# Attention: subtractions and a sum from VectorE to GpSimd, and a new stage order on every queue

## The chip, the cores and the metric
The kernel runs on one core of a Trainium2 chip. The metric is the device time of one execution in microseconds (us); it is judged on the median of several executions. Engines: PE is TensorE (matmul), DVE is VectorE, ACT is ScalarE, POOL is GpSimd, SP issues the DMAs.

## The reference
One decoder layer on x (16 batches of 128 tokens, width 256) and ctx_512 (16 x 128 x 64). Three blocks, each followed by a residual sum and a layer norm:

```
x = layernorm(x + self_attention(x))      # 16 query heads of 16, ONE key/value head, causal
x = layernorm(x + cross_attention(x, ctx, ctx))  # 32 query heads of 8, 8 key/value heads, no mask
x = layernorm(x + moe(x))                 # 8 experts, top 2 per token, plus a base MLP for all
```

Everything is float32. The kernel keeps that accuracy by splitting an operand into a rounded high part and the remainder (low = value - high), and multiplying high by high, high by low and low by high.

## The kernel before, in words
There are two blocks. `attention` does both attentions and also prepares data for the second block: it splits the expert weights into high and low halves and writes them back to DRAM. `experts` does the routing and the MLPs; the change does not touch it. The attention block ends at about 389 us of the span.

In `attention` one **batch** of 128 tokens is the unit of work, and a batch goes through some 25 stages. Names that begin with `s_` are self-attention, with `c_` cross-attention, with `x2_` the hand-over to the experts, with `w_` the split of the expert weights (one sixteenth per batch). The stages of one batch lie on all engines: PE multiplies, DVE takes maxima and subtracts, ACT copies, rounds and exponentiates, POOL does sums with both inputs in SBUF, SP loads and stores.

Five tables set the order: `PE_ORDER`, `ACT_ORDER`, `DVE_ORDER`, `POOL_ORDER`, `SP_ORDER`. An entry is (stage, unit, delta). `run` (line 307) walks the table once per **step** and issues, in step s, the entry's stage for batch s + delta. So one step holds stages of several batches, each at another point of its way, and a whole step does one batch's worth of work. An engine works its queue strictly in this order: an instruction that waits for a semaphore holds everything behind it. There is no barrier between steps, so the engines need not be in the same step at the same time.

The stages that matter here, in the order of a batch: `load_xT` on SP loads the transposed input; `s_split` rounds it on ACT (L456) and subtracts on POOL (L397); `s_qkv` multiplies; `s_bias` adds on DVE (L607); `s_rows` rounds on ACT and subtracts on DVE (L612, L614); `s_turn` transposes on PE and is copied out by ACT (L478); `s_max`, `s_shift`, `s_main`, `s_exp`, `s_sum`, `s_out` make the softmax and the weighted sum; `s_proj` and `s_res` project (L801 to L803) and add the residual (L684); a layer norm ends in `s_ln` (L736), which writes x1. `c_rows` splits x1 for cross-attention (ACT L541, DVE L747), then `c_turn`, `c_max`, `c_shift`, `c_main`, `c_exp`, `c_sum`, `c_out` follow; `c_res` (L783) adds x1, a second norm ends in `c_ln` (L787), and `x2_turn`, `x2_logit` hand over. Apart from this run `c_keys` (ACT rounds, DVE subtracts in L742, POOL spreads the keys in L428) and the weights: `load_w`, `w_high` on ACT (L560), `w_low` in three thirds on DVE (L757), `store_w`.

Score tiles go through a ring of 2 slots in PSUM, small results through a ring of 3, so PE may write a tile only when DVE or ACT has read the one that lay there.

Of the kernel before, what the change touches and what calls it, by code (L numbers as in the profile page):

```python
# [18 lines left out]
P = 128  # L19
# [32 lines left out]


PE_ORDER = [
    ("s_proj", 0, 1), ("c_max", 2, 0), ("s_main", 0, 2), ("s_turn", 0, 3), ("c_max", 3, 0), ("s_res", 0, 1), ("s_main", 1, 2),
    ("c_shift", 0, 0), ("s_max", 0, 3), ("c_sum", 1, -1), ("c_main", 0, 0), ("c_out", 0, -1), ("s_sum", 0, 2), ("c_main", 1, 0),
    ("s_max", 1, 3), ("c_turn", 0, 1), ("s_qkv", 0, 4), ("c_main", 2, 0), ("s_shift", 0, 3), ("c_max", 0, 1), ("x2_logit", 0, -3),
    ("s_out", 0, 2), ("c_main", 3, 0), ("x2_turn", 0, -2), ("c_max", 1, 1), ("c_sum", 0, 0),
]
# [6 lines left out]
DVE_ORDER = [
    ("w_low", 2, 0), ("s_den", 0, 1), ("s_out", 0, 1), ("c_max", 1, 0), ("s_rows", 0, 3), ("s_proj", 0, 1), ("c_max", 2, 0),
    ("c_stats", 0, -2), ("c_keys", 0, 1), ("c_aggr", 0, -2), ("c_max", 3, 0), ("s_res", 0, 1), ("s_turn", 0, 3), ("s_stats", 0, 1),
    ("c_newton", 0, -2), ("s_aggr", 0, 1), ("c_shift", 0, 0), ("s_newton", 0, 1), ("c_newton", 1, -2), ("s_newton", 1, 1),
    ("c_newton", 2, -2), ("s_newton", 2, 1), ("s_max", 0, 3), ("s_ln", 0, 1), ("c_ln", 0, -2), ("c_den", 0, -1), ("w_low", 0, 1),  # L70
    ("c_out", 0, -1), ("c_rows", 0, 1), ("w_low", 1, 1), ("s_max", 1, 3), ("c_res", 0, -1), ("s_bias", 0, 4), ("s_shift", 0, 3),
    ("c_max", 0, 1),
]
# [142 lines left out]
def attention(nc, x, xT, ctx, ctxT, wqkvT, bqkv, woT, bo, consts, stream, ident, eps, base_gu, base_down,  # L216
# [3 lines left out]
    with ExitStack() as scope:  # L220
# [160 lines left out]
        @block.gpsimd  # L381
        def _(pool):

            for p in range(2):
                pool.memset(v_s[p][:], 0.0)
                zero = pool.memset(v_c[p][:], 0.0)
            zero.then_inc(sem["values_set"], 1)
            pool.wait_ge(sem["values_set"], 1)
            for p in range(2):
                pool.memset(v_s[p][:, HD:HD + 1], 1.0)  # L390
                one = pool.memset(value_places(v_c[p])[:, :, :, XD:XD + 1], 1.0)
            one.then_inc(sem["values_set"], 1)
            def s_split(seq, unit):

                p = seq.odd
                wait(pool, sem["xT_hi_set"], seq)
                pool.tensor_tensor(xT_lo[p][:], xT_in[p][:], f32(xT_hi[p][:]), ALU.subtract).then_inc(sem["xT_split"], 1)  # L397
                if seq.i is None and seq.off == 0:
                    pool.wait_ge(sem["w_hi"], 2)
                    pool.tensor_tensor(wo_lo[:], raw_wo[:], f32(wo_hi[:]), ALU.subtract).then_inc(sem["wo_split"], 1)  # L400

            def split_base(seq, unit):

                k = seq.off - 1
                if k == 0:
                    pool.wait_ge(base_loaded, 48)
                if k in (0, 1):
                    pool.tensor_copy(base_hi[:, k, :], raw_base[:, k, :]).then_inc(sem["base_high"], 1)
                    pool.wait_ge(sem["base_high"], k + 1)
                    pool.tensor_tensor(base_lo[:, k, :], raw_base[:, k, :], f32(base_hi[:, k, :]), ALU.subtract).then_inc(base_split, 1)  # L410

            def bias(seq, unit):

                p = seq.odd
                wait_loaded(pool, x_loaded, seq)
                if seq.i is None and seq.off == 0:
# [168 lines left out]
        def _(dve):  # L585
# [158 lines left out]
            def c_rows(seq, unit):  # L744
                wait(dve, sem["c_rows_hi"], seq)
                for a in range(2):
                    ins = dve.tensor_tensor(  # L747
                        rows_c[:, 4 * a:4 * a + 4, 32:64].rearrange("p g (j d) -> p g j d", j=4),
                        x1[seq.off % UNROLL][:, P * a:P * a + P].rearrange("p (j g d) -> p g j d", j=4, g=4),
                        f32(rows_c[:, 4 * a:4 * a + 4, 0:32]).rearrange("p g (j d) -> p g j d", j=4), ALU.subtract)  # L750
                ins.then_inc(sem["c_rows_lo"], 1)

            def w_low(seq, third):
                p, n = seq.odd, HALF // 3
                if third == 0:
                    wait(dve, sem["w_high"], seq, 2)
                dve.tensor_tensor(halves[p][:, 1, n * third:n * third + n], raw_w[p][:, n * third:n * third + n],  # L757
                                  f32(halves[p][:, 0, n * third:n * third + n]), ALU.subtract).then_inc(sem["w_low"], 1)
# [20 lines left out]
            def c_res(seq, unit):
                wait(dve, sem["c_ctx"], seq)  # L780
                wait(dve, sem["x1_set"], seq)
                wait(dve, sem["x2_set"], seq.back(2))
                dve.tensor_tensor(pre2[seq.odd][:], ctx_c[:], x1[seq.off % UNROLL][:], ALU.add).then_inc(sem["c_res"], 1)  # L783
# [8 lines left out]
            run(dve, DVE_ORDER, dict(s_bias=s_bias, s_rows=s_rows, s_turn=s_turn, s_max=s_max, s_shift=s_shift, s_out=s_out,
                                     s_proj=s_proj, s_res=s_res, s_ln=s_ln, c_keys=c_keys, c_rows=c_rows, c_max=c_max,
                                     c_shift=c_shift, c_out=c_out, c_res=c_res, c_ln=c_ln, s_den=s_den, c_den=c_den, s_stats=s_stats,
                                     c_stats=c_stats, s_aggr=s_aggr, c_aggr=c_aggr, s_newton=s_newton, c_newton=c_newton, w_low=w_low))
# [894 lines left out]
```

## Time and profile before

| | us |
|---|---|
| median of 3 executions (698.84 to 703.6) | 703.19 |
| span of the profiled execution, first to last instruction | 696.4 |
| attention block, from the start to the last hand-over | 389 |
| PE / DVE / ACT / POOL busy over the span | 580.7 / 446.6 / 314.9 / 142.6 |

No own time is given for the profiled execution beside its span; the span lies 2.4 us below the fastest of the three executions and 6.8 us below their median. Busy shares over the whole span mix two blocks with different limits. In the rows below, a line begins with the start in us and the duration, or with a stretch of the span; an engine's name with a q means its queue (SPq issues a DMA); the square bracket at the end of a row is the idle time of the engine ahead of it and what ended it.

### The profile page before, as it was taken

Reading aid. Unit: us, or ns where it says so; the run is one execution under the profiler, and the core shown is the slowest. Engines: PE = TensorE matmul, PEld = TensorE weight load, DVE = VectorE, ACT = ScalarE, POOL = GpSimd, SP = SyncE. Lnnn points to the kernel's source line nnn. Section 1 sums busy time; section 2 is a strip of 40 time slices with the busy share of each in tenths; the row PEclk is TensorE's granted clock in tenths of the full one; section 3 lists DMA queues with packets and bytes.
Section 4 is the critical chain, followed back from the end, with each engine's and each line's share of the span. In section 5 each row is a group of like instructions: output and inputs, shape, how many; then the busy total and the mean of one; then the engine's idle time right before and its main releaser. Section 6 shows DMA issues by size and latency. Waiting matters only on the chain. (4 is left out here: it accounts for less than half of the span.)

```text
span 696.4 us, 10895 instructions
## 1 busy us (share of the span) xinstructions
PE 580.7 (83%) x3224; PEld 415.8 (60%) x3251; DVE 446.6 (64%) x988; ACT 314.9 (45%) x673; POOL 142.6 (20%) x159
## 2 busy tenths in 40 slices
PE   2767877976798778889876698999999999999982
PEld 2444544554555455555433476888878787887872
DVE  4688677966887779879884583344433443344396
ACT  2447566664766566768753311223223222323214
POOL 2511111011011110111110002134334333432100
PEclk9999898988989899999998699999999999999997
DMA  8113444124413442244432690015446544111523
GB/s 266 37 63 107 149 160 167 62 105 168 151 41 143 167 166 99 88 148 160 166 116 90 210 354 30 9 53 170 167 168 223 187 145 174 42 55 30 168 74 121
DMA packets 54438, 90.44 MB, mean 130 GB/s; under 512 B 6284, under 2 KB 25231, under 8 KB 54384
## 3 DMA queue, kind: packets, MB, share of 16 engines
q1 hardware_dynamic: 50640, 80.43, 33.2%
q0 software_dynamic: 3744, 9.31, 4.2%
q8 instruction: 30, 0.49, 0.3%
q14 instruction: 24, 0.20, 0.1%
HBM read 56.18 MB, written 34.47 MB: 130 GB/s over the span
## 5 line engine op out<-in xcount | busy, mean ns | idle before, releaser
L485 ACT ACTIVATE prob<-scores 128x1024 f32<-128x1024 f32 x96 | 97.9, 1020 | 16.3 <-PE scores L938 11.4
L1174 ACT ACTIVATE silu<-inner 128x512 f32<-128x512 f32 x55 | 32.9, 598 | 152.1 <-PE inner L1556 110.6
L1334 DVE TENSOR_TENSOR hT<-hiddenT,hT 128x512 fp32r<-128x512 f32 x39 | 27.0, 691 | 87.9 <-ACT hT L1180 87.9
L631 DVE TENSOR_REDUCE max_c<-scores 128x8 f32<-128x1024 f32 x64 | 77.6, 1212 | 5.6 <-PE scores L928 5.2
L1551 PE MATMUL inner<-weights,sT_hi 128*128 x156 | 68.7, 440 | 0.5 <-issue 0.3
L1140 POOL DMA_INDIRECT chosen_y<-lane_hot,to_row x39 | 40.0, 1026 | 133.1 <-DVE lane_hot L1349 133.1
L419 POOL TENSOR_TENSOR x_bias<-x_in,b_o 128x256 f32<-128x256 f32 x16 | 11.6, 726 | 257.6 <-DMA x_in<-in_x 257.6
L1552 PE MATMUL inner<-weights,sT_hi 128*128 x156 | 61.5, 394 | 0.0
L928 PE MATMUL scores<-k_c,q_c 96*128 96x512 f32 x128 | 45.3, 435 | 17.2 <-DVE max_c L631 17.2
L1134 POOL DMA_INDIRECT rows<-x,from_row x39 | 38.2, 979 | 83.6 <-DVE from_row L1316 72.0
L938 PE MATMUL scores<-q_c,k_c 128*128 128x512 f32 x128 | 46.0, 441 | 6.3 <-ACT prob L485 5.7
L1556 PE MATMUL inner<-weights,sT_lo 128*128 x156 | 49.1, 396 | 0.0
L631 DVE TENSOR_REDUCE max_s<-scores 128x8 f32<-128x1024 f32 x32 | 39.1, 1223 | 8.1 <-PE scores L838 8.1
L801 PE MATMUL misc<-wo_hi,ctxT_hi 128*128 128x256 f32 x32 | 13.0, 408 | 36.9 <-ACT q_s L478 36.9
L862 PE MATMUL scores<-q_s,k_s 128*128 128x512 f32 x64 | 42.8, 726 | 0.3 <-DVE max_c L631 0.3
L1586 PE MATMUL y<-weights,hT 128*128 x156 | 42.3, 304 | 0.5 <-ACT hT L1180 0.5
L838 PE MATMUL scores<-k_s,q_s 96*128 96x256 f32 x128 | 40.7, 434 | 0.0
L938 PEld LDWEIGHTS scores<-q_c,k_c 128*128 128x128 f32 x128 | 19.8, 192 | 34.4 <-issue 23.1
L1587 PE MATMUL y<-weights,hT 128*128 x156 | 39.1, 282 | 0.0
L951 PE MATMUL sums<-prob,v_c 128*32 128x512 f32 x256 | 36.8, 652 | 0.0
L1186 ACT CAST sT_hi<-turned 128x256 fp32r<-128x256 f32 x39 | 14.5, 372 | 45.6 <-PE turned L1572 45.6
L428 POOL TENSOR_TENSOR k_c<-k_split,cst 96x512 fp32r<-96x512 f32 x32 | 32.6, 1040 | 12.1 <-DVE k_split L742 12.1
(218 smaller groups left out, 1392.5 us busy)
## 6 DMA issues: line engine op xcount, KB each, us to landing
split_w<-halves SPq DMA_DIRECT2D x32, 768.0 KB, 5.7
weights<-split_w SPq DMA_DIRECT2D x8, 3072.0 KB, 13.7
raw_w<-in_expert_w SPq DMA_DIRECT2D x16, 768.0 KB, 4.6
weights<-chosen_y SPq DMA_DIRECT2D x8, 512.0 KB, 8.5
xT_in<-in_xT SPq DMA_DIRECT2D x16, 128.0 KB, 4.6
x_in<-in_x SPq DMA_DIRECT2D x16, 128.0 KB, 3.6
x<-stream SPq DMA_DIRECT2D x16, 128.0 KB, 4.5
ctxT_in<-in_ctxT SPq DMA_DIRECT2D x16, 96.0 KB, 4.0
```

What stands on the lines that cost most here:

```text
L485: act.activation(prob[:, m, :], scores[:, n, :], ACT.Exp, scale=scale).then_inc(sem[exped], 1)
L631: dve.tensor_reduce(out_[:, 8 * unit:8 * unit + 8], scores[:, n, :].rearrange("p (h k) -> p h k", k=S), AX.X, ALU.max).then_inc(sem[read], 1)
L838: mm = pe.matmul(scores[:, n, at + 256 * v:at + 256 * v + 256], q_s[p][0:96, 4 * unit + 2 * bank + v, :], k_s[p][0:96], start=False, stop= ...
L862: mm = pe.matmul(scores[:, n, at:at + 512], k_s[p][:, b, :], q_s[p][:, 4 * bank:4 * bank + 4, :], start=False, stop=True)
L928: mm = pe.matmul(scores[:, n, 512 * v:512 * v + 512], q_c[p][0:96, 2 * unit + v, :], k_c[p][0:96, unit // 2], start=True, stop=True)
L938: mm = pe.matmul(scores[:, n, 512 * v:512 * v + 512], k_c[p][:, a, 2 * (unit % 2) + v, :], q_c[p][:, 4 * a:4 * a + 4, :], start=True, stop ...
L1140: pool.indirect_dma_start(out=shared, out_offset=bass.IndirectOffsetOnAxis(ap=to_row[:, j:j + 1], axis=0), in_=y_rows[j % 3], in_offset=No ...
L1551: pe.matmul(into, sT_hi[j % 2][:, k, :], w(0, k), start=(k == 0), stop=False)
L1552: pe.matmul(into, sT_hi[j % 2][:, k, :], w(1, k), start=False, stop=False)
L1556: mm = pe.matmul(into, sT_lo[j % 2][:, k, :], w(0, k), start=False, stop=(k == 1))
L1586: pe.matmul(into, hT[:, j % 2, 0, P * c:P * c + P], w(0, c), start=(c == 0), stop=False)
L1587: pe.matmul(into, hT[:, j % 2, 0, P * c:P * c + P], w(1, c), start=False, stop=False)
```

## The change
Four DVE stages move to POOL: `s_rows` (the low part of the queries and keys), `c_rows` (the low part of x1), `w_low` (the low part of the expert weights) and `c_res` (the sum of cross-attention and x1). Their bodies are the same, with `pool.` for `dve.`. The subtraction of `c_keys` stays on DVE. All five order tables are new; the other stages and their waits are as before.

```diff
+            def s_rows(seq, unit):
+                wait(pool, sem["s_rows_hi"], seq)
+                pool.tensor_tensor(rows_s[:, 0:8, 32:64], qkv[:, 0:D].rearrange("p (n c) -> p n c", c=32),
+                                   f32(rows_s[:, 0:8, 0:32]), ALU.subtract)
...
+            def c_rows(seq, unit):
+                wait(pool, sem["c_rows_hi"], seq)
...
+            def c_res(seq, unit):
+                wait(pool, sem["c_ctx"], seq)
...
+                pool.tensor_tensor(pre2[seq.odd][:], ctx_c[:], x1[seq.off % UNROLL][:], ALU.add).then_inc(sem["c_res"], 1)
+            def w_low(seq, third):
...
+                    wait(pool, sem["w_high"], seq, 2)
+                pool.tensor_tensor(halves[p][:, 1, n * third:n * third + n], raw_w[p][:, n * third:n * third + n],
+                                   f32(halves[p][:, 0, n * third:n * third + n]), ALU.subtract).then_inc(sem["w_low"], 1)
...
 SP_ORDER = [
-    ("load_xT", 0, 4), ("load_ctx", 0, 2), ("load_base", 0, 2), ("load_x", 0, 2), ("store_w", 0, 0), ("load_w", 0, 3),
-    ("store_x2", 0, -2),
+    ("load_xT", 0, 4), ("store_x2", 0, -6), ("load_base", 0, 0), ("load_w", 0, 2), ("load_x", 0, 2), ("load_ctx", 0, 1),
+    ("store_w", 0, 0),
 ]
```

**SP's queue**, one step in the middle of the attention; `raw_w` is the load of expert weights, `split_w` their store, `xT_in` the load of the transposed input. Before:

```order
L363 DMA raw_w<-in_expert_w 128x1536 [waits w_low]
L374 DMA x<-stream 128x256 [waits x2_set]
L337 DMA xT_in<-in_xT 128x2x128 [waits xT_split]
L351 DMA ctxT_in<-in_ctxT 96x2x128 [waits ctx_v_set,ctx_k_lo]
L352 DMA ctx_in<-in_ctx 128x64
L345 DMA x_in<-in_x 128x256 [waits x_biased]
L369 DMA split_w<-halves 128x3x512 [waits w_low]
```

In the change:

```order
L338 DMA xT_in<-in_xT 128x2x128 [waits xT_split]
L375 DMA x<-stream 128x256 [waits x2_set]
L364 DMA raw_w<-in_expert_w 128x1536 [waits w_low]
L346 DMA x_in<-in_x 128x256 [waits x_biased]
L352 DMA ctxT_in<-in_ctxT 96x2x128 [waits ctx_v_set,ctx_k_lo]
L353 DMA ctx_in<-in_ctx 128x64
L370 DMA split_w<-halves 128x3x512 [waits w_low]
```

The load of xT stood right behind the load of weights, which waits for `w_low`; now the load of weights comes behind it, and ahead of it stands the store of the step before, behind the loads of ctx. SP loads xT for batch s + 4 as before, but ACT's `s_split` takes batch s + 3 in its step s, where it took s + 4.

**The moved stages.** Before, on DVE, behind the second layer norm of a step (`rden_c`, `ctx_c` are `c_out`; `halves` is `w_low`; `pre` is `c_res`):

```order
L764 RECIPROCAL rden_c<-misc 128x32
L757 TENSOR_TENSOR halves<-raw_w,halves 128x512
L773 TENSOR_TENSOR ctx_c<-misc,rden_c 128x4x4x8 x2
L747 TENSOR_TENSOR rows_c<-x_1,rows_c 128x4x32 x2
L757 TENSOR_TENSOR halves<-raw_w,halves 128x512
L631 TENSOR_REDUCE max_s<-scores 128x8
L783 TENSOR_TENSOR pre_1<-ctx_c,x_3 128x256
```

In the change, on POOL, one step:

```order
L429 TENSOR_TENSOR k_c<-k_split,cst 96x512 [waits c_main_full,ctx_k_lo]
L429 TENSOR_TENSOR k_c<-k_split,cst 96x512
L437 TENSOR_TENSOR rows_s<-qkv,rows_s 128x8x32 [waits s_rows_hi]
L439 TENSOR_TENSOR rows_s<-qkv,rows_s 128x32
L457 TENSOR_TENSOR pre_1<-ctx_c,x_1 128x256 [waits x1_set,c_ctx]
L420 TENSOR_TENSOR x_bias<-x_in,b_o 128x256 [waits s_res_read,x_loaded0]
L463 TENSOR_TENSOR halves<-raw_w,halves 128x512 [waits w_high]
L398 TENSOR_TENSOR xT_lo<-xT_in,xT_hi 128x256 [waits xT_hi_set]
L447 TENSOR_TENSOR rows_c<-x_0,rows_c 128x4x32 [waits c_rows_hi]
L447 TENSOR_TENSOR rows_c<-x_0,rows_c 128x4x32
```

Two more thirds of `w_low` close POOL's step. It has thirteen instructions per step where it had four, and the first of them, `k_c`, waits until PE has finished the last `c_main` of the batch two before (`c_main_full`).

## Rows read from the trace of the kernel before

**Rows 1.** Busy time by stretch; each stretch runs from one x1 write to the next.
```profile
core 0: us, PE busy (x) PEld busy (x) DVE busy (x) ACT busy (x) POOL busy (x), PEclk, DMA share, GB/s
150.22:174.48 24.26, 18.86 (x107) 11.66 (x107) 18.08 (x42) 14.54 (x34) 3.40 (x4) 0.86 0.35 121
...
285.26:306.11 20.85, 16.81 (x100) 10.10 (x94) 17.91 (x42) 13.10 (x30) 3.40 (x4) 0.92 0.41 140
306.11:325.48 19.37, 18.17 (x119) 11.02 (x121) 18.00 (x43) 15.44 (x34) 2.74 (x3) 1.00 0.40 142
```

**Rows 2.** Timeline, all engines, one turn of the wait for xT.
```profile
250.08 0.68 DVE L757 TENSOR_TENSOR halves<-raw_w,halves 128x512 fp32r<-128x512 f32 x1
...
250.79 0.35 SPq L363 DMA_DIRECT2D raw_w<-in_expert_w  x1
...
251.66 0.43 SPq L337 DMA_DIRECT2D xT_in<-in_xT  x1
...
256.28 0.40 ACT L456 CAST xT_hi<-xT_in 128x256 fp32r<-128x256 f32 x1 [3.22 <-DMA xT_in<-in_xT]
...
258.22 0.55 PE L801 MATMUL misc<-wo_hi,ctxT_hi 128*128 128x256 f32 x1 [2.89 <-ACT q_s L478]
...
259.88 0.42 DVE L684 TENSOR_TENSOR pre<-misc,x_bias 128x256 f32<-128x256 f32 x1 [3.19 <-PE misc L803]
```

**Rows 3.** Waits, 100 to 340 us: total, times, longest.
```profile
ACT xT_hi L456 <- DMA xT_in<-in_xT: 32.2, 9, 4.8
```

**Rows 4.** Timeline, PE: one matmul of `s_main` after the stop and far from one.
```profile
259.73 0.99 PE L862 MATMUL scores<-q_s,k_s 128*128 128x512 f32 x1
...
338.02 0.58 PE L862 MATMUL scores<-q_s,k_s 128*128 128x512 f32 x1
```

**Rows 5.** Timeline, PE: two neighbours with no wait between them.
```profile
311.86 0.71 PE L928 MATMUL scores<-k_c,q_c 96*128 96x512 f32 x2
...
312.40 0.51 PE L970 MATMUL misc<-gate,xT 128*128 128x8 f32 x4
```

**Rows 6.** Groups by form, DVE, 0 to 400 us: the stages that move.
```profile
L757 DVE TENSOR_TENSOR halves<-raw_w,halves 128x512 fp32r<-128x512 f32 x48 | 32.0, 666 | 0.0
...
L747 DVE TENSOR_TENSOR rows_c<-x,rows_c 128x128 fp32r<-128x128 f32 x32 | 7.8, 283 | 0.8 <-ACT rows_c L541 0.7
...
L783 DVE TENSOR_TENSOR pre<-ctx_c,x 128x256 f32<-128x256 f32 x16 | 6.7, 416 | 0.1
L612 DVE TENSOR_TENSOR rows_s<-qkv,rows_s 128x256 fp32r<-128x256 f32 x16 | 6.7, 416 | 1.1 <-ACT v_s L471 1.0
```

**Rows 7.** Groups by form, POOL, whole span.
```profile
L428 POOL TENSOR_TENSOR k_c<-k_split,cst 96x512 fp32r<-96x512 f32 x32 | 32.6, 1040 | 12.1 <-DVE k_split L742 12.1
...
L419 POOL TENSOR_TENSOR x_bias<-x_in,b_o 128x256 f32<-128x256 f32 x16 | 11.6, 726 | 257.6 <-DMA x_in<-in_x 257.6
...
L400 POOL TENSOR_TENSOR wo_lo<-raw_wo,wo_hi 128x512 fp32r<-128x512 f32 x1 | 1.3, 1284 | 1.7 <-ACT wo_hi L459 1.7
```

**Rows 8.** Timeline, DVE and POOL side by side in a first step.
```profile
34.37 0.73 POOL L397 TENSOR_TENSOR xT_lo<-xT_in,xT_hi 128x256 fp32r<-128x256 f32 x1 [7.37 <-ACT xT_hi L456]
34.48 0.91 DVE L742 TENSOR_TENSOR k_split<-ctxT_in,k_split 32x256 fp32r<-32x256 f32 x1
```

**Rows 9.** One line's view, DVE: shortest, median, longest in ns.
```profile
L742 DVE TENSOR_TENSOR k_split<-ctxT_in,k_split x16: 416/417/907, 34.5 to 352.7; 32x256 fp32r<-32x256 f32 x16
```

**Rows 10.** Timeline: the first x1, the last x1, the last hand-over.
```profile
40.76 0.41 DVE L736 TENSOR_SCALAR x<-pre,mv_s,t_s 128x256 f32<-128x256 f32 x1
...
357.64 0.41 DVE L736 TENSOR_SCALAR x<-pre,mv_s,t_s 128x256 f32<-128x256 f32 x1
...
387.88 0.99 PE L970 MATMUL misc<-gate,xT 128*128 128x8 f32 x4 [0.55 <-ACT xT L570]
```

**Rows 11.** One line's view of the weight store on SP: issue to landing.
```profile
DMA to landing us min/median/max: 3.6/5.7/7.7
```

More of the change, by code:

```diff
@@ L54 @@
 PE_ORDER = [
[L55 to L58, printed above, removed]
+    ("c_main", 0, -1), ("s_sum", 0, 1), ("c_main", 1, -1), ("s_max", 1, 2), ("c_turn", 0, 0), ("s_out", 0, 1),
@@ L59 @@
+    ("c_max", 0, 0), ("c_main", 2, -1), ("s_shift", 0, 2), ("s_proj", 0, 1), ("c_sum", 0, -1), ("c_main", 3, -1),
+    ("c_max", 1, 0), ("s_res", 0, 1), ("x2_turn", 0, -4), ("c_max", 2, 0), ("c_sum", 1, -1), ("c_max", 3, 0),
+    ("s_turn", 0, 3), ("s_main", 0, 2), ("s_qkv", 0, 4), ("c_shift", 0, 0), ("s_main", 1, 2), ("x2_logit", 0, -4),
+    ("s_max", 0, 3), ("c_out", 0, -1),
 ]
 ACT_ORDER = [
-    ("s_proj", 0, 1), ("x2_read", 0, -3), ("s_split", 0, 4), ("s_exp", 0, 2), ("s_turn", 0, 3), ("c_log", 0, -2),
@@ L62 @@
-    ("c_rsqrt", 0, -2), ("w_high", 1, 1), ("s_log", 0, 1), ("s_rsqrt", 0, 1), ("s_exp", 1, 2), ("c_read", 0, -1),
-    ("c_values", 0, 1), ("c_exp", 0, 0), ("c_rows", 0, 1), ("s_read", 0, 2), ("c_exp", 1, 0), ("c_turn", 0, 1), ("c_exp", 2, 0),
-    ("w_high", 0, 2), ("c_keys", 0, 2), ("c_exp", 3, 0), ("s_rows", 0, 4), ("x2_logit", 0, -3),
+    ("s_log", 0, -1), ("s_rsqrt", 0, -1), ("s_exp", 0, 0), ("c_values", 0, -1), ("s_split", 0, 3), ("s_exp", 1, 0),
+    ("x2_logit", 0, -6), ("c_rows", 0, -1), ("c_exp", 0, -2), ("s_read", 0, 0), ("c_exp", 1, -2), ("c_turn", 0, -1),
@@ L65 @@
+    ("c_log", 0, -4), ("s_rows", 0, 2), ("s_proj", 0, 0), ("c_exp", 2, -2), ("c_exp", 3, -2), ("c_rsqrt", 0, -4),
+    ("w_high", 0, 2), ("w_high", 1, 2), ("c_keys", 0, 1), ("x2_read", 0, -5), ("c_read", 0, -2), ("s_turn", 0, 2),
 ]
 DVE_ORDER = [
-    ("w_low", 2, 0), ("s_den", 0, 1), ("s_out", 0, 1), ("c_max", 1, 0), ("s_rows", 0, 3), ("s_proj", 0, 1), ("c_max", 2, 0),
-    ("c_stats", 0, -2), ("c_keys", 0, 1), ("c_aggr", 0, -2), ("c_max", 3, 0), ("s_res", 0, 1), ("s_turn", 0, 3), ("s_stats", 0, 1),
@@ L69 @@
[L69 to L72, printed above, removed]
+    ("c_max", 2, -1), ("s_stats", 0, 0), ("c_newton", 0, -4), ("s_aggr", 0, 0), ("c_max", 3, -1), ("s_turn", 0, 2),
@@ L73 @@
+    ("s_newton", 0, 0), ("c_newton", 1, -4), ("s_newton", 1, 0), ("c_newton", 2, -4), ("s_bias", 0, 3), ("s_newton", 2, 0),
+    ("c_shift", 0, -1), ("s_ln", 0, 0), ("s_max", 0, 2), ("c_ln", 0, -4), ("c_stats", 0, -3), ("c_aggr", 0, -3),
+    ("c_den", 0, -2), ("c_keys", 0, 1), ("c_out", 0, -2), ("s_max", 1, 2), ("s_den", 0, 1), ("s_out", 0, 1), ("c_max", 0, 0),
+    ("s_proj", 0, 1), ("s_shift", 0, 2), ("c_max", 1, 0), ("s_res", 0, 1),
 ]
 POOL_ORDER = [
-    ("base_split", 0, 0), ("c_keys", 0, -3), ("x_bias", 0, -1), ("s_split", 0, 1),
+    ("c_keys", 0, 1), ("s_rows", 0, 3), ("base_split", 0, -4), ("c_res", 0, -2), ("x_bias", 0, 3), ("w_low", 0, 3),
@@ L76 @@
+    ("s_split", 0, 5), ("c_rows", 0, 1), ("w_low", 1, 3), ("w_low", 2, 3),
 ]
 SP_ORDER = [
-    ("load_xT", 0, 4), ("load_ctx", 0, 2), ("load_base", 0, 2), ("load_x", 0, 2), ("store_w", 0, 0), ("load_w", 0, 3),
-    ("store_x2", 0, -2),
+    ("load_xT", 0, 4), ("store_x2", 0, -6), ("load_base", 0, 0), ("load_w", 0, 2), ("load_x", 0, 2), ("load_ctx", 0, 1),
+    ("store_w", 0, 0),
 ]
@@ L431, in c_keys @@
                 ins.then_inc(sem["ctx_k_set"], 1)
-            run(pool, POOL_ORDER, dict(s_split=s_split, x_bias=bias, c_keys=c_keys, base_split=split_base))
+            def s_rows(seq, unit):
+                wait(pool, sem["s_rows_hi"], seq)
+                pool.tensor_tensor(rows_s[:, 0:8, 32:64], qkv[:, 0:D].rearrange("p (n c) -> p n c", c=32),
+                                   f32(rows_s[:, 0:8, 0:32]), ALU.subtract)
+                pool.tensor_tensor(rows_s[:, 8, 64:96].rearrange("p (r d) -> p r d", d=HD),
+                                   qkv[:, D:D + HD].unsqueeze(1).broadcast_to([P, 2, HD]),
+                                   f32(rows_s[:, 8, 0:32]).rearrange("p (r d) -> p r d", d=HD), ALU.subtract)\
+                    .then_inc(sem["s_rows_lo"], 1)
+            def c_rows(seq, unit):
+                wait(pool, sem["c_rows_hi"], seq)
+                for a in range(2):
+                    ins = pool.tensor_tensor(
+                        rows_c[:, 4 * a:4 * a + 4, 32:64].rearrange("p g (j d) -> p g j d", j=4),
+                        x1[seq.off % UNROLL][:, P * a:P * a + P].rearrange("p (j g d) -> p g j d", j=4, g=4),
+                        f32(rows_c[:, 4 * a:4 * a + 4, 0:32]).rearrange("p g (j d) -> p g j d", j=4), ALU.subtract)
+                ins.then_inc(sem["c_rows_lo"], 1)
+            def c_res(seq, unit):
+                wait(pool, sem["c_ctx"], seq)
+                wait(pool, sem["x1_set"], seq)
+                wait(pool, sem["x2_set"], seq.back(2))
+                pool.tensor_tensor(pre2[seq.odd][:], ctx_c[:], x1[seq.off % UNROLL][:], ALU.add).then_inc(sem["c_res"], 1)
+            def w_low(seq, third):
+                p, n = seq.odd, HALF // 3
+                if third == 0:
+                    wait(pool, sem["w_high"], seq, 2)
+                pool.tensor_tensor(halves[p][:, 1, n * third:n * third + n], raw_w[p][:, n * third:n * third + n],
+                                   f32(halves[p][:, 0, n * third:n * third + n]), ALU.subtract).then_inc(sem["w_low"], 1)
+            run(pool, POOL_ORDER, dict(s_split=s_split, x_bias=bias, c_keys=c_keys, base_split=split_base, s_rows=s_rows, c_rows=c_rows,
+                                       c_res=c_res, w_low=w_low))
         @block.scalar
@@ L742, in c_keys @@
                 dve.tensor_tensor(k_split[64:96], ctxT_in[p][64:96], f32(k_split[64:96]), ALU.subtract).then_inc(sem["ctx_k_lo"], 1)
[L744 to L758, printed above, removed]
             def c_den(seq, unit):
@@ L777, in c_out @@
                 ins.then_inc(sem["c_ctx"], 1)
[L779 to L783, printed above, removed]
             def c_ln(seq, unit):
@@ L791, in _ @@
             dve.wait_ge(sem["weights_loaded"], 32)
[L792 to L795, printed above, removed]
+            run(dve, DVE_ORDER, dict(s_bias=s_bias, s_turn=s_turn, s_max=s_max, s_shift=s_shift, s_out=s_out,
+                                     s_proj=s_proj, s_res=s_res, s_ln=s_ln, c_keys=c_keys, c_max=c_max,
+                                     c_shift=c_shift, c_out=c_out, c_ln=c_ln, s_den=s_den, c_den=c_den, s_stats=s_stats,
+                                     c_stats=c_stats, s_aggr=s_aggr, c_aggr=c_aggr, s_newton=s_newton, c_newton=c_newton))
         @block.tensor
```

8 lines of the change are left out of this document (removed).

## The prediction
> **What bounds the kernel now.** The page's totals mix two blocks, so I first cut the span by stretches, from one write of x1 to the next; each stretch is one step, one batch's worth of work. The chain of waits is no help for the attention block (it covers the experts and puts the rest down to issue), so the steps are read from the stretches, the list of waits and the timeline. The steps are 19.4 to 24.3 us long, while DVE, the busiest engine beside PE, is busy 18.0 us in each of them [rows 1]. The work is the same every time; what differs is a stop. The list of waits names it: between 100 and 340 us ACT stands nine times, up to 4.8 us, for the load of xT [rows 3].
>
> The timeline shows where the stop is made [rows 2]. DVE ends the last third of `w_low` at 250.76. SP, whose queue holds the load of weights until then, issues it at 250.79, and only behind it, at 251.66, the load of xT. That lands 4.6 us later; ACT has been idle for 3.22 us when `s_split` starts at 256.28. Behind it on ACT stand an exponential and the copies of q (L478), PE waits for these 2.89 us, and DVE waits for PE 3.19 us. So one late DMA stops all three engines in every step. It costs more than its own length: after the stop PE's matmul of L862 takes 0.99 us, far from one 0.58 [rows 4], and the granted clock of the stretches is 0.86 and 0.92 of 2.4 GHz where the stop is there, 1.00 where it isn't [rows 1].
>
> The last stretch of rows 1, 306.11 to 325.48, is the experiment that the trace makes by itself: no xT is left to load, all other stages but `s_split` are there, and the step takes 19.37 us at the full clock, DVE busy 18.00 of it. So without the stop **DVE bounds the step**.
>
> **What the change does, part by part.**
>
> *The load of xT.* In the new queue of SP it has the store of weights and the loads of ctx ahead of it. These wait for `c_values` of the batch s - 1, which ACT issues at the front of its step s, right ahead of `s_split` for s + 3. The xT for s + 4 is issued after that, so it is used a whole step later, some 17 us against a landing of 4.6. The stop goes. What is late next: the weight store now waits for `c_values` too, and `w_high` of the same ACT step waits for that store (L558, L559) to be landed. The store lands in 5.7 us, at most 7.7 [rows 11]; with some 2 us of issue ahead of it that is 8 to 10, and between `c_values` and `w_high` ACT has about two thirds of a step to work, 11 us. Covered, by 1 to 3 us; I cost it at nothing, and at up to 2 us a step if the cover goes.
>
> *Off DVE.* `w_low` 32.0, `c_rows` 7.8, `c_res` 6.7, `s_rows` 6.7 us over 16 steps [rows 6] are 53.2 / 16 = 3.3 us a step. 18.0 - 3.3 leaves 14.7.
>
> *Onto POOL.* The form of `w_low` took 1.28 us on POOL (L400), 1.9 times DVE's 0.67; a 128x256 sum 0.73 [rows 6, 7]. The strided forms of `s_rows` and `c_rows` are not in the trace on POOL: a 128x128 piece of `c_rows` lies between half of 0.73 and 0.73; on the line through 0.73 and 1.28 it is 0.45, which I take, since the length is the nearest thing known of it. The 128x32 rest of `s_rows` is 0.2 on the same line. Per step: `k_c` 2 x 1.04, `x_bias` and `xT_lo` 2 x 0.73, `c_res` 0.73, `s_rows` 0.93, `c_rows` 0.9, `w_low` 3 x 1.28: **9.9 us**. That is hidden as long as nobody waits for POOL. Two do: PE's `s_turn` for `s_rows`, `c_turn` for `c_rows`. `k_c` now stands ahead of `s_rows` and waits for the end of `c_main` on PE; from there PE has `c_max`, `s_res`, `c_sum` and four more groups to do, about 4 us, and POOL needs 2.08 + 0.93 = 3.0. Hidden with 1 us to spare, or less.
>
> *The next bound.* In the stretch without the stop ACT was busy 15.44, and `s_split` adds 0.40: 15.8 [rows 1, 2]. PE's 18.17 holds tails: a record of 0.71 us has its neighbour's start 0.54 behind it when nothing waits [rows 5], so each stop of PE adds 0.17 to its busy time; with some ten stops PE needs about 16.5. So ACT and PE bound the step at 16 to 16.5, DVE at 14.7 comes behind. The lower end of the step is ACT's 15.8, the upper the measured 19.4. I take 15.8 plus the 1.4 us (19.37 - 18.00) that the best present step leaves its bounding engine idle, plus 0.2 for a stop of DVE explained under the second rival: **17.4 us**. It is nearer to the lower end because three engines lose the same neighbour.
>
> *More steps.* The spread of batches over the tables grows, from 23 steps to 27, but empty steps cost no time: a batch's own chain is as long as before, with POOL's slower pieces in it twice (0.4 each). I take 0 for the filling (bounds: 6 us either way, half a short step) and +1 us for the emptying.
>
> **The sum.** From the first x1 at 40.76 to 306.11 there are 12 steps of 22.1 us [rows 10, 1]: 12 x (22.1 - 17.4) = 56.4 us gained. The next three, to 357.64, took 51.5 and lose 2.0 for the first (19.4 to 17.4) and 2.2 each, two thirds of DVE's 3.3, for the others: 6.4. The end loses 1. Together -61.8. The experts keep their time. Against the profiled execution that is a span of 696.4 - 61.8 = 634.6; what lies around its span isn't shown, so I carry the difference to the median of 703.19, which is 6.8 above the span: **641 us**.
>
> **The rivals.**
>
> 1. *The forecast*, steps of 16.6 to 18.2: 631 to 651 us. Chance 0.60. A step near ACT's own 15.9, 623 to 631: 0.05.
>
> 2. *DVE and POOL block each other, and hand-offs run late*: 0.25. The trace shows the first: `k_split`, with both inputs in SBUF, takes 0.42 us, but 0.91 where `xT_lo` runs on POOL, and ends just behind it [rows 8, 9]. `k_split` stays on DVE, POOL becomes busy 9.9 of 17.4, and in the new tables it meets `w_low`. It costs 0.5 on average and DVE has gaps to hide it; the forecast holds 0.2. If `s_rows` also comes late to PE by its 1 us of slack, steps are 18.2 to 20.2: 651 to 675. For it speaks that the order is tight everywhere, against it that four of the five large pairs of SBUF inputs leave DVE. The Trainium skill, "SBUF — State Buffer", section "Who interferes with whom", says that a VectorE instruction with two SBUF inputs and a GpSimd instruction that reads SBUF exclude each other, the later one waiting for the whole of the earlier. The trace agrees: 0.91 for 0.42. In full, from rows: `k_split` and the last Newton step of each of the two norms each wait for a whole 1.28: 3.8 a step with no gap to hide it, 641 + 12 x 3.8 = 687; I give that end 0.03 of the next case's chance.
>
> 3. *It does not do what it says*: the load's stop goes, but DVE's relief is worth nothing, as ACT and PE stop for each other in the two-slot ring. Then steps stay at 19.4: 12 x 2.7 = 32.4, 672 us, with the end at 687 above. Chance 0.06, of it 0.02 within 1%.
>
> 4. *Slower: POOL becomes the bound.* The place is its queue, one after another with waits for ACT and DVE between; the price 9.9 us a step at the rows' rates. From 22.1 / 9.9 = 2.2 times these rates on, the kernel is slower; strided pieces and blocking would have to do that. The nearest row for such a stretching is DVE's 0.91 for 0.42, a factor of 2.2 [rows 8, 9], there for one instruction that met another; if every instruction of POOL were drawn out so, its sum would be 22 us and the time that of before, and at 2.4 times 23.8 us, 703 + 12 x 1.7 = 723.. Chance 0.04.
>
> **The numbers.** 641 is the likeliest case. 624 to 672 takes in cases 1 and 2 but their ends; some 0.15 lie outside. About 1% is what a measurement can tell from no change. Faster by over 1%: 0.60 + 0.05 + 0.25 + 0.04 = 0.94; within 1%: 0.02; slower: 0.04.
>
> **What would show it.** In the changed profile: no wait of ACT for xT in the steady steps; x1 written every 17 to 18 us; granted clock 1.00 in nearly all stretches; DVE busy about 15 a step; POOL about 10; ACT over 85% busy. The load step is wrong if ACT still waits for a DMA (xT, or the store ahead of `w_high`); the POOL step if PE waits for `s_rows` or `c_rows`; the step length if DVE's `k_split` lengthens to over 1 us and engines wait behind it. The forecast falls as a whole if x1 comes every 19 us or more.

## The result and the profile after

The changed kernel takes **616.65 us** (median of 4 runs, 616.57 to 616.94), the kernel before 701.3 in the runs beside it (698.84 to 703.6): a ratio of 0.8815, 95% interval 0.8773 to 0.8858. The forecast was 641 us with a range from 624; the kernel is 24 us faster than forecast and lies below the range. The direction was right, the size was not. Some executions of a kernel are slower at a lower granted clock: the ratios here and below compare each kernel's faster executions, the medians are over all of them.

The stretches from one write of x1 to the next, cut as in [rows 1]. Columns: stretch, its length, then busy us and number of records of PE, of PE's weight loads, of DVE, ACT and POOL, granted clock, share of the DMA engines, GB/s.

```profile
core 0: us, PE busy (x) PEld busy (x) DVE busy (x) ACT busy (x) POOL busy (x), PEclk, DMA share, GB/s
117.04:133.96 16.92, 16.89 (x113) 10.91 (x113) 16.36 (x33) 14.76 (x34) 11.93 (x13) 1.00 0.58 180
133.96:151.24 17.28, 16.44 (x107) 10.29 (x107) 16.78 (x34) 14.15 (x32) 13.28 (x15) 1.00 0.49 168
183.84:199.92 16.08, 16.06 (x108) 10.26 (x108) 15.52 (x33) 14.46 (x33) 9.91 (x12) 1.00 0.56 181
199.92:216.04 16.12, 16.09 (x108) 10.28 (x108) 15.53 (x33) 14.47 (x33) 9.92 (x12) 1.00 0.49 171
```

A steady step is now 16.1 us, where it was 19.4 to 24.3 [rows 1]. PE's records cover all but 0.03 us of it; DVE has 15.5, ACT 14.5, POOL 9.9. Two steps are longer, 16.9 and 17.3, and POOL is busier in them. The clock is 1.00 in all four.

The waits between 60 and 260 us: engine, tile and line that waited, what released it; total us, times, longest.

```profile
POOL k_c L429 <- PE scores L940: 44.2, 13, 3.5
POOL rows_c L447 <- ACT rows_c L575: 20.1, 12, 3.4
ACT ctxT_hi L544 <- PE misc L900: 6.4, 13, 1.4
PE misc L886 <- DVE ctx_c L781: 1.8, 5, 0.5
PEld scores L940 <- DVE q_c L668: 0.3, 2, 0.2
```

ACT's waits for xT [rows 3] are gone. The long waits are POOL's; PE and DVE wait for POOL nowhere in these steps, ACT once (1.1 us). PE's largest own wait (L886, for DVE) adds up to 1.8 us over all of these steps. The first and last rows of the sum, x1 and the end of the attention block (timeline; the last row is the copy of the last logits):

```profile
38.88 0.41 DVE L760 TENSOR_SCALAR x<-pre,mv_s,t_s 128x256 f32<-128x256 f32 x1
...
232.13 0.41 DVE L760 TENSOR_SCALAR x<-pre,mv_s,t_s 128x256 f32<-128x256 f32 x1
...
277.63 0.41 DVE L760 TENSOR_SCALAR x<-pre,mv_s,t_s 128x256 f32<-128x256 f32 x1
...
307.75 0.17 ACT L599 COPY logits<-misc 128x8 f32<-128x8 f32 x1 [1.18 <-PE misc L972]
```

Twelve steps took 232.13 - 38.88 = 193.25 us, 16.1 each, where the sum had 17.4. That is 12 x 1.3 = 15.6 of the 19.5 us by which the span (615.1) came out shorter than the forecast's 634.6. The next three steps took 45.5 us (forecast 45.1). The first x1 came 1.9 us earlier than before; the emptying, from the last x1 to the copy of the last logits, took 30.1 us, before 31.3, where I had put 1 more. The rest of the miss lies outside the span: I had carried 6.8 us from span to median, and it is 1.6.

### The profile page after: what moved, and what is told of

It reads as the page before. It is cut to its first block and busy times, and to the rows that moved or that the text cites. A ratio compares the mean times of both kernels' runs of the same rounds, so it can differ in the third digit from the quotient of the medians.

```text
span 615.1 us, 10906 instructions
## 1 busy us (share of the span) xinstructions
PE 552.7 (90%) x3235; PEld 404.4 (66%) x3251; DVE 406.8 (66%) x860; ACT 315.6 (51%) x673; POOL 246.3 (40%) x287
## 5 line engine op out<-in xcount | busy, mean ns | idle before, releaser
L463 POOL TENSOR_TENSOR halves<-raw_w,halves 128x512 fp32r<-128x512 f32 x48 | 63.1, 1328 | 0.3 <-ACT halves L594 0.3
L953 PE MATMUL sums<-prob,v_c 128*32 128x512 f32 x256 | 35.4, 627 | 0.9 <-ACT prob L519 0.9
L840 PE MATMUL scores<-k_s,q_s 96*128 96x256 f32 x128 | 34.9, 385 | 0.0
L864 PE MATMUL scores<-q_s,k_s 128*128 128x512 f32 x64 | 34.3, 595 | 0.2 <-DVE max_c L655 0.2
L1558 PEld LDWEIGHTS inner<-weights,sT_lo 128*128 128x128 f32 x156 | 29.4, 188 | 6.9
```

The costliest lines, as they stand in the source:

```text
L463: pool.tensor_tensor(halves[p][:, 1, n * third:n * third + n], raw_w[p][:, n * third:n * third + n], f32(halves[p][:, 0, n * third:n * thi ...
L1558: mm = pe.matmul(into, sT_lo[j % 2][:, k, :], w(0, k), start=False, stop=(k == 1))
```

## The experiments

The executions of one kernel scatter by some us, so the steps are read from the profiles, as starts of x1; the median stands beside them. The kernel before had medians of 698 to 706 in these runs.

### The load, the stages and the tables, one by one

Three kernels fill the square between before and after. **e1_load** is the kernel before with the load of xT one step earlier:

```
-    ("load_xT", 0, 4), ("load_ctx", 0, 2), ...
+    ("load_xT", 0, 5), ("load_ctx", 0, 2), ...
```

> The kernel before with one edit: the load of xT stands one step earlier in SP's table. Theory (the stop for xT and DVE's length are two separate terms): the twelve steps go from 22.1 to DVE's 19.4 us, 12 x 2.7 = 32 us less, about 669 us, and ACT has no wait for xT; PE then waits for DVE. Rival (the load was nearly the whole of the gain, the tables made the rest possible only by chance): steps of 17 us or less, below 645 us. Rival (the stop only changes place, to the next late hand-off): steps stay above 21 us, over 690 us.

**e2_old_pool** has that edit too, and the four stages on POOL as in the change, with the old tables of PE, ACT and SP:

```
 DVE_ORDER: without w_low, s_rows, c_rows, c_res
 POOL_ORDER = [
+    ("w_low", 2, 0), ("s_rows", 0, 3), ("x_bias", 0, 2), ("s_split", 0, 4), ("base_split", 0, 4), ("c_keys", 0, 1),
+    ("w_low", 0, 1), ("c_rows", 0, 1), ("c_res", 0, -1), ("w_low", 1, 1),
 ]
```

> The old tables of PE, ACT and SP with the load of xT one step earlier, and the four stages (w_low, s_rows, c_rows, c_res) on GpSimd, in the places in its queue that they had on DVE. Theory (the offload frees DVE, the new tables take the gaps out): DVE is busy about 15 us a step, but PE still has the old order with its waits for hand-offs, now through POOL, so the steps are 17 to 18.5 us, 640 to 655 us. Rival (offloading is the whole gain, the order adds nothing): steps of 16.1 us as in the changed kernel, about 620 us. Rival (the order is the whole gain): steps as with the load's edit alone, 19.4 us, about 669 us.

**e3_new_dve** has the new tables, and the four stages on DVE:

```
 DVE_ORDER, new, with
+    ("s_ln", 0, 0), ("w_low", 0, 2), ... ("c_ln", 0, -4), ("c_rows", 0, 0), ... ("c_keys", 0, 1), ("w_low", 1, 2),
+    ("c_out", 0, -2), ("c_res", 0, -2), ("s_max", 1, 2), ("w_low", 2, 2), ... ("s_proj", 0, 1), ("s_rows", 0, 3),
```

> The new tables of PE, ACT and SP, with the four stages back on DVE, put between its other stages where their inputs are there. Theory: DVE has 15.5 + 3.3 = 18.8 us of records a step, less about 0.5 that it no longer loses beside POOL, so it bounds the steps at 18 to 19 us, 645 to 660 us. Rival (the new order alone gives the dense PE): steps of 16.1 to 16.5 us, 617 to 625 us. Rival (the new tables are worth nothing while DVE bounds): 19.4 us or more, 669 us or more.

| | median us (runs) | ratio to before, 95% | 12 steps from the first x1, mean |
|---|---|---|---|
| before | 700.26 (688.7 to 772.19) | 1 | 22.1 |
| e1_load | 657.59 (656.73 to 660.68) | 0.9487 (0.9367 to 0.9607) | 18.5 |
| e2_old_pool | 656.37 (653.7 to 661.54) | 0.9478 (0.9334 to 0.9621) | 17.9 |
| e3_new_dve | 656.63 (650.52 to 659.27) | 0.9471 (0.935 to 0.9593) | 18.3 |
| changed kernel | 616.65 (616.57 to 616.94) | 0.8815 (0.8773 to 0.8858) | 16.1 |

The last row is from its own runs above. One steady stretch of each, first e1_load, then e2_old_pool, then e3_new_dve, columns as above:

```profile
210.19:228.95 18.76, 17.04 (x109) 10.13 (x107) 18.44 (x43) 14.47 (x32) 3.42 (x4) 1.00 0.46 154
```

```profile
190.49:208.28 17.79, 16.67 (x109) 10.15 (x107) 15.36 (x35) 14.48 (x33) 9.85 (x12) 1.00 0.47 164
```

```profile
205.07:223.50 18.43, 16.41 (x108) 10.28 (x108) 17.95 (x42) 14.39 (x34) 3.50 (x4) 1.00 0.48 158
```

By its steps and its median the load alone is worth 43 us, by the ratio 5% or some 36, not the 32 expected: with no stop DVE fills the step (18.44 of 18.76), and the step is shorter than the one stretch without the stop that I had for it (19.37). On top of that, moving the stages alone gives nothing that can be told in the times (656.4; the steps are 0.6 us shorter, but the first x1 comes 3.3 us later, at 47.30 for 43.98), and new tables alone give nothing (656.6); both together give another 40. The steps of e2 and e3 lie where the theory had them, the time of e2 1 us above its range. In e1 DVE bounds, and its steps show it. In the stretch above, the last of the small instructions that refine the root in the second norm (the last Newton step, L724) stands beside POOL's `k_c` and ends with it, at 227.8; in the last of the twelve steps it takes 0.6 us less:

```profile
226.97 0.85 DVE L724 SCALAR_TENSOR_TENSOR t_c<-t_c,r_c 128x1 f32<-128x1 f32 x1
...
264.50 0.25 DVE L724 SCALAR_TENSOR_TENSOR t_c<-t_c,r_c 128x1 f32<-128x1 f32 x1
```

```profile
247.71:265.87 18.16, 16.31 (x105) 10.10 (x107) 17.84 (x42) 14.12 (x32) 3.43 (x4) 1.00 0.45 154
265.87:284.00 18.13, 16.82 (x109) 10.13 (x107) 17.81 (x42) 14.13 (x32) 2.74 (x3) 1.00 0.43 152
```

With DVE's busy time the step shrinks by as much, 0.6 us, and 0.32 us of DVE's idle stays. The second of these lines is the step of rows 1 without `s_split`: 18.13 here, 19.37 there. In e3 DVE is busy 17.95 of 18.43, so it likely bounds there too; no run tests that. Where DVE bounds, a better order has little to gain. In e2 DVE is free, 15.4 of 17.8, but no engine is busy over 94%: there something else holds the step, the same to 0.01 us from step to step. All three rivals that gave the whole gain to one part are out.

### What holds 17.79 us in the old order

The waits of e2_old_pool between 100 and 250 us, and then a piece of DVE's timeline in one of its steps (start, duration, line, idle time ahead of it and what ended it):

```profile
PEld scores L940 <- DVE q_c L668: 9.0, 9, 1.0
DVE max_s L655 <- PE scores L840: 8.9, 9, 1.0
PE scores L930 <- DVE max_c L655: 5.3, 9, 0.6
```

```profile
192.98 1.22 DVE L655 TENSOR_REDUCE max_s<-scores 128x8 f32<-128x1024 f32 x1 [0.98 <-PE scores L840]
...
203.85 0.41 DVE L708 TENSOR_TENSOR pre<-misc,x_bias 128x256 f32<-128x256 f32 x1
204.18 0.41 DVE L647 TENSOR_TENSOR k_s<-misc,cst 96x256 fp32r<-96x256 f32 x1
...
205.31 1.22 DVE L668 TENSOR_TENSOR q_c<-misc,cst 32x1024 fp32r<-32x1024 f32 x1
```

In every step PE stands 1.0 us for DVE's shift of q_c, and DVE stands 1.0 us for PE's scores of s_max. PE's `c_main` can start only when q_c ends, at 206.53; DVE's next row maximum comes behind `c_main`, `c_out`, `s_sum` and `s_max` in PE's queue. So it looks like a loop: DVE from one row maximum to the shift, PE from `c_main` to the next `s_max`. Three probes put a known piece of extra work on one engine of this kernel. **q1_pe** repeats the router's logits on PE, off that loop; **q2_dve_loop** repeats a sum on DVE into a spare tile, ahead of L708; **q3_pe_loop** repeats PE's transposes of `c_out`:

```
q1_pe:        -  for k in range(2):                    +  for k in (0, 1, 0, 1):          (x2_logit)
q2_dve_loop:  +  dve.tensor_tensor(spare[seq.odd][:], misc[:, n, 0:D], x_bias[seq.odd][:], ALU.add)
q3_pe_loop:   -  for j in range(4):                    +  for j in (0, 1, 2, 3, 0, 1, 2, 3):  (c_out)
```

> The old tables with the load's edit and the four stages on GpSimd (steps of 17.79 us, no engine busy over 94%), with the router's logits issued twice (0.45 us more on PE). Theory (a loop of hand-offs through PE's queue sets 17.79; PE's own work is 15.9): the steps grow only by what of the 0.45 lies on that loop, and PE idles as long as before, so 17.8 to 18.25 us, at the upper end where the logits stand between two hand-offs. Rival (PE bounds there too, only slower): PE's idle of some 1.7 us takes the 0.45 and the steps stay at 17.79 within 0.05.

> The old tables with the load's edit and the four stages on GpSimd, and one more sum of DVE from PSUM into a spare tile ahead of pre1 (0.41 us). Theory (the 17.79 us are a loop: DVE from the row maximum of s_max through the row maxima of c_max to the shift of c, then PE from c_main to the next s_max): this instruction lies on the loop, the steps grow by all of it, 18.2 us, though DVE is busy 15.4 of 17.8. Rival (no loop of these two; DVE's idle takes it, as PE's idle took 0.45 of the logits): 17.8 to 17.9 us.

> The same kernel, with PE's four transposes of c_out issued twice (about 0.4 us), in the piece of PE's queue between c_main and s_max. Theory (the same loop): here PE's work lies on it, the steps grow by 0.3 to 0.45 us, to 18.1 to 18.25, where the logits' 0.45 at another place of the same queue gave 0.0. Rival (PE has 1.7 us of idle to take it): 17.8 to 17.9 us.

One steady stretch of q1_pe, one of q2_dve_loop, three in a row of q3_pe_loop:

```profile
171.83:189.63 17.80, 17.09 (x113) 10.58 (x111) 15.37 (x35) 14.58 (x33) 9.66 (x12) 1.00 0.48 163
```

```profile
157.37:175.49 18.12, 16.75 (x109) 10.18 (x107) 15.69 (x35) 14.47 (x33) 9.82 (x12) 1.00 0.46 161
```

```profile
138.96:156.75 17.79, 16.66 (x108) 10.38 (x103) 15.36 (x35) 14.07 (x32) 9.81 (x13) 1.00 0.47 164
156.75:175.29 18.54, 17.07 (x111) 10.59 (x112) 15.76 (x34) 14.76 (x33) 9.83 (x12) 1.00 0.45 157
175.29:194.03 18.74, 17.61 (x116) 10.83 (x120) 15.94 (x34) 15.05 (x33) 9.66 (x12) 1.00 0.45 155
```

0.45 us more of PE at the logits cost nothing: what I had written down as the rival, that PE's idle takes it, happened; that fits a loop on which this piece of PE's queue does not lie. DVE's extra sum, 0.33 us from start to start, cost all of it, 17.79 to 18.12, in an engine that is busy 15.4. That is what the loop predicts and a bound by any engine's sum does not. q3 grew too, by 0.48 on the mean of seven steps (128.24 / 7 = 18.32, where the same seven of e2 have 124.90 / 7 = 17.84), about the 0.4 that was put in or a little more, but unevenly: two of the seven stayed at 17.79. So DVE's half of the loop is shown; PE's half is likely and not settled. In the changed kernel PE's wait for q_c is 0.3 us in twelve steps (above) instead of 9.0 in nine. Which entries of the new tables take it out was not tested.

### What bounds the changed kernel

Four probes on the changed kernel, each with one more instruction (or group) a step:

```
p1_pe:    x2_logit's matmuls twice, as in q1_pe
p2_dve:   +  dve.tensor_scalar(spare[seq.odd][:], pre2[seq.odd][:], ...)      ahead of x2's write (L789)
p3_act:   +  act.copy(spare[p][:], xT_in[p][:])                                ahead of L490
p4_pool:  +  pool.tensor_tensor(spare[p][:], x_in[p][:], b_o[:], ALU.add)      ahead of L420
```

> The changed kernel, PE's group of the router's logits is issued twice (0.36 us more on PE a step, from one start to the next). Theory (PE is dense and bounds the step): the undisturbed steps grow by all of it, 16.1 to 16.5 us. Rival (a loop of hand-offs through all engines bounds, PE only looks full): the steps grow by less than half, to 16.25 us at most.

> The changed kernel, DVE does the normalisation of x2 twice, the first time into a spare tile (0.41 us more on DVE a step). Theory (PE bounds, DVE has 0.5 to 0.6 us to spare): steps of 16.1 to 16.2 us. Rival (a loop of hand-offs, or DVE beside PE, bounds): 16.4 to 16.6 us.

> The changed kernel, ACT copies xT twice, the first time into a spare tile (0.40 us more on ACT a step). My prediction had ACT as the bound at 15.8 us and its gap on top; the theory now is that ACT has 14.5 us of work and 1.6 to spare: steps of 16.1 us. Rival (ACT bounds, or is part of a loop that does): 16.4 to 16.5 us.

> The changed kernel, GpSimd adds the bias to x twice, the first time into a spare tile (0.73 us more on GpSimd a step, two inputs in SBUF). Theory (GpSimd has 6 us to spare, and what meets DVE costs little): steps of 16.1 to 16.2 us. Rival (late hand-offs through GpSimd's queue, c_rows above all, or its blocking of DVE, decide): 16.4 to 16.9 us.

Their steady stretches, in this order:

```profile
182.10:198.44 16.34, 16.34 (x112) 10.79 (x112) 15.21 (x34) 14.48 (x33) 9.95 (x12) 1.00 0.54 178
```

```profile
204.24:220.40 16.16, 16.02 (x108) 10.24 (x108) 15.59 (x35) 14.45 (x33) 9.96 (x12) 1.00 0.49 171
```

```profile
184.08:200.21 16.13, 16.11 (x108) 10.30 (x108) 15.53 (x34) 14.68 (x34) 9.93 (x13) 1.00 0.56 179
```

```profile
203.54:220.08 16.54, 16.03 (x108) 10.24 (x108) 16.04 (x33) 14.15 (x32) 10.61 (x13) 1.00 0.47 167
```

One execution of each took 616.73, 625.0, 621.94 and 621.55 us; the steps say more. ACT's extra copy cost nothing, so ACT is not the bound; the copy's record is 0.41 us, but the next one starts 0.31 behind it, and ACT's busy time grew by 0.21. PE's 0.45 (start of one group to the start of the next matmul) cost 0.24, half: between my two expectations. PE is without a gap at 16.34, so its own need in the changed kernel is 16.34 - 0.45 = 15.89, and 0.2 of the 16.1 is somebody else's. POOL's 0.73 cost 0.4, though POOL is idle 6 us a step: the theory that PE alone bounds fell here. Late hand-offs through POOL were the other way to lose it, but in the list of waits PE stands for DVE in every step and nowhere for POOL (100 to 240 us of p4_pool):

```profile
PE misc L888 <- DVE ctx_c L783: 3.8, 8, 0.5
```

DVE's groups between 187 and 236 us in p4_pool, then in the changed kernel between 184 and 232 (count; busy us, mean ns; idle before):

```profile
L750 DVE SCALAR_TENSOR_TENSOR t_c<-t_c,r_c 128x1 f32<-128x1 f32 x3 | 1.9, 641 | 0.0
L791 DVE TENSOR_SCALAR stream<-pre,mv_c,t_c 128x256 f32<-128x256 f32 x3 | 1.7, 568 | 0.0
```

```profile
L766 DVE TENSOR_TENSOR k_split<-ctxT_in,k_split 32x256 fp32r<-32x256 f32 x3 | 2.5, 838 | 0.1
...
L789 DVE TENSOR_SCALAR stream<-pre,mv_c,t_c 128x256 f32<-128x256 f32 x3 | 1.2, 404 | 0.0
...
L748 DVE SCALAR_TENSOR_TENSOR t_c<-t_c,r_c 128x1 f32<-128x1 f32 x3 | 0.4, 149 | 0.0
```

The longer queue of POOL now meets the last Newton step (0.149 to 0.641 us) and the write of x2 (0.404 to 0.568): DVE's busy time rises from 15.53 to 16.04 of 16.54. In one such step POOL's `w_low` runs from 200.53 to 201.82, and the Newton step that started at 201.19 ends at 201.83. In the changed kernel it meets `k_split`, 0.84 where it takes 0.42 alone [rows 9]: 0.42 lost in every step. DVE's 15.53 and small gaps of 0.5 (16.54 - 16.04 in p4) make 16.0 to 16.1; so DVE, lengthened beside POOL, is level with PE. That is a sum, and f1 below tests it. In p2 the extra 0.41 found `k_split` at 0.44 instead of 0.84, and cost 0.06 of a step. The Trainium skill, "SBUF — State Buffer", section "Who interferes with whom", says that a VectorE instruction with two SBUF inputs and a GpSimd instruction that reads SBUF exclude each other; the trace agrees, with 0.84 for 0.42.

### The two long steps, and the keys

**e4_base_late** moves the split of the base expert's weights on POOL eight steps later. **f1_keys** also puts the keys' subtraction on POOL:

```
e4:  -  ("base_split", 0, -4)          +  ("base_split", 0, -12)
f1:  also, DVE_ORDER without ("c_keys", 0, 1), and in POOL's c_keys
     +  wait(pool, sem["w_low"], seq.back(-1), 3)
     +  wait(pool, sem["c_rows_lo"], seq.back(1))
     +  wait(pool, sem["ctx_k_hi"], seq)
     +  pool.tensor_tensor(k_split[64:96], ctxT_in[p][64:96], f32(k_split[64:96]), ALU.subtract).then_inc(sem["ctx_k_lo"], 1)
```

> The changed kernel with the split of the base expert's weights on GpSimd eight steps later, in the emptying. Theory (the two steps of 16.9 and 17.3 us are long because 3.4 us of this split on GpSimd make c_rows late): all steps are 16.1 us, 1.5 to 2.5 us less than the changed kernel, 614 to 615.5 us. Rival (they are long because the base weights' loads on the DMA queues, or DVE's lengthened x1 write, hold them): no change, 616.5 us, and the two steps stay at 17 us. If the split then delays the experts, 618 us or more.

> The changed kernel unchanged, on the chip on which the two next ones run, for the comparison with them: steps of 16.1 us but for the two of 16.9 and 17.3. Both theories: 613 to 622 us, by how far the clock falls in the filling and the emptying of this chip.

> The split of the base weights eight steps later, beside the changed kernel on one chip. Theory: the 2.1 us that its steps lost in the first look are there in the times too, 2 us (0.3%) below the changed kernel. Rival: what the steps lose comes back in the emptying (the split's 6.9 us of GpSimd stand ahead of the experts), within 1 us of the changed kernel.

> As the one before, and the subtraction of the keys on GpSimd too, ahead of k_c, with a wait of GpSimd for its own instruction before. Theory (in the changed kernel DVE, with 0.42 us a step in which the keys' subtraction stands behind GpSimd, is level with PE, whose own need is 16.34 - 0.45 = 15.9 us): steps of 15.9 us, 2 to 3 us less than with the base split alone. Rival A (PE alone bounds at 16.1 and what DVE loses beside GpSimd costs nothing): steps stay at 16.1. Rival B (GpSimd's queue decides: its 0.73 us more make k_c and s_rows late, as 0.73 more on the bias lengthened the steps by 0.4): 16.4 us or more.

> The keys' subtraction on GpSimd and the base split late, timed again, since the first time's runs were split between two levels of the clock in the filling, the emptying and the experts. Theory: steps of 15.9 us as before, and with the clock of the changed kernel 612 to 615 us, 0.875 to 0.880 of the kernel before. Rival: the gain of the steps is lost to the clock in the emptying, 617 us or more.

First e4_base_late, the places of the two long steps, and then the version with the keys (f1_again):

```profile
117.00:133.13 16.13, 16.10 (x108) 10.30 (x108) 15.53 (x33) 14.47 (x33) 9.91 (x12) 1.00 0.57 181
133.13:149.26 16.13, 16.09 (x108) 10.28 (x108) 15.55 (x33) 14.45 (x33) 9.91 (x12) 1.00 0.56 180
```

```profile
148.38:164.25 15.87, 15.87 (x108) 10.33 (x108) 14.78 (x32) 14.46 (x33) 10.46 (x13) 1.00 0.54 183
```

Both theories held in the steps. Without the base split all steps are 16.1: the two long ones were POOL's, and the last x1 comes 2.1 us earlier (275.53 for 277.63). Without `k_split` DVE falls to 14.78 and the step to 15.87, PE without a gap, at the need that p1 gave. POOL has 0.73 us more to do in f1 too (`k_split`), and the step is shorter all the same: so it was DVE's lengthening that cost p4 its 0.4, rather than POOL's length as such. In the times, expected at 614 to 615.5 and 612 to 615 us, this is lost in the scatter:

| | median us (runs) | ratio to before, 95% |
|---|---|---|
| after_again | 618.57 (616.89 to 620.08) | 0.8843 (0.8813 to 0.8874) |
| e4_base_late, e4_again | 618.44 (613.55 to 622.27), 617.09 (613.78 to 623.61) | 0.8922 (0.8842 to 0.9002), 0.8801 (0.8763 to 0.8838) |
| f1_keys, f1_again | 618.25 (608.26 to 620.88), 615.8 (611.04 to 620.39) | 0.8773 (0.8717 to 0.8829), 0.8832 (0.8766 to 0.8898) |

So neither is shown to beat the changed kernel: the twelve steps gain 2 and 5 us, but executions of one kernel differ by up to 13 us here.

## Why the prediction was wrong, step by step

- **The stop for xT: right in kind, short in size.** It is gone, and the store and `w_high` behind it cost nothing in the steady steps, as costed. By e1 it was worth 22.1 - 18.5 = 3.6 us a step, where the sum had 22.1 - 19.4 = 2.7.
- **Off DVE: near.** 14.7 forecast, 15.5 measured, of which 0.42 is `k_split` waiting for POOL. The rest is the relief, which was smaller than 3.3: between e1's step of 18.16 and e2 DVE's busy time falls by 17.84 - 15.36 = 2.5. I had added up records, and records overlap (in e2's rows above, L708 takes 0.41 us and the next one starts 0.33 behind it). The sum had also left out the 128x32 rest of `s_rows` (L614, 0.2 us a step).
- **Onto POOL: right.** 9.9 forecast, 9.91 measured; PE waits for neither `s_rows` nor `c_rows`, as costed.
- **The next bound: wrong engine.** I took ACT at 15.8 with PE close behind. ACT is busy 14.5 and took p3's copy for nothing: its busy time in the stretch that I read was higher than in steady steps. PE needs 15.89, where "about 16.5" had been worked out, and DVE is level with the step.
- **The step length: this is the step that failed.** 17.4 was ACT's sum plus 1.4 us, the time that the best old step left its bounding engine idle, plus 0.2. The measured step is 16.1 and leaves PE next to no idle. The 1.4 was not even the old order's: the stretch of rows 1 that I took for a clean experiment has 119 records of PE and the one ahead of it 100, where the steps of e1 from 173 us on have 105 to 109, so it still held work left over from the step before. The same step in e1, with the old tables, leaves DVE 0.32 us idle. e2, which has the offload and the old tables, has steps of 17.79, near what I forecast, but with a gap that another thing makes, the hand-offs between DVE and PE; that the numbers lie close is luck. The error behind it: **I forecast the offload, and carried the gap of one old step over to a new order**, though the reordering was half of the change. I never asked of the new tables which hand-offs they remove. It cost 15.6 us, and the lower end of my range, a step near ACT's 15.9, had a chance of 0.05.
- **The 0.2 for a stop of DVE: the right size.** f1 without `k_split` on DVE has 15.9 for 16.1. The second rival's mechanism is real and its late hand-offs are not.
- **Filling: can't be told; emptying: the wrong way.** The same kernel had its first x1 at 38.88 and 42.13 in two runs. Its emptying took 30.1 and 29.9 us, one less than before, not one more.
- **From span to median: wrong by 5 us.** In all runs here the time lies 1.8 to 2.6 us above the span of the same execution. The rest of my 6.8 lies within the scatter of the kernel before; I carried a difference between executions as if it were part of each.
- **The rivals.** The third, that only the load's stop goes, would have left 672; e1 shows that even the load alone gives 657.6. The fourth, POOL as the bound, is out: POOL waits 3.4 us a step for PE. In p4 its length cost time, through DVE.

## What to carry to other kernels

An idle time that you read from a step belongs to that step and its order of the queues; count its records first, as it may hold work left over from the step before. Where a change rewrites the order, price the gap again: start from the engines' own sums as the lower end, follow each hand-off that makes the gap through the new queues, and give the dense case a chance of its own. And a repeated instruction of known length is a good probe: what it adds to the step tells whether its place is on the path, where busy shares do not (0.45 us on PE cost 0 in one order and 0.24 in the other; 0.33 on DVE cost 0.33 at 86% busy).

## What the hardware showed that I had not expected

- An instruction with one large SBUF input lengthens beside POOL too: the write of x1 takes 0.41 us, but 0.78 in the two steps with the base split, and 0.78 to 0.79 again in after_again in these steps, and 0.41 to 0.42 in e4_base_late. The section of the Trainium skill named above, "Who interferes with whom" in "SBUF — State Buffer", counts this form (an elementwise operation with scalars) among those that can, in some modes, hold the port pair that both engines share; the trace agrees.
- The waiting moves. The 0.42 us that `k_split` lost to POOL vanished as soon as PE's step was 0.24 longer (p1: DVE busy 15.21 instead of 15.53, `k_split` 0.43 again). Part of a busy time is a wait that gives way, so DVE's 96% was no bound of its own.
